# A two-layer transformer phase: two items in step, or one item's heads beside the gated layer of the item ahead

**Profile.** How to read it: one execution, slowest core, us unless ns; L and a number is a source line. 1 busy time by engine, 2 the same in 40 slices (tenths; PEclk the granted TensorE clock), 3 DMA queues, 4 the chain that set the end, 5 groups by cost and what they waited for, 6 DMA issues and landing times.

```text
span 2268.7 us, 36346 instructions
## 1 busy us (share of the span) xinstructions
PE 1752.2 (77%) x10600; PEld 1439.1 (63%) x10600; DVE 1398.9 (62%) x4003; ACT 873.2 (38%) x2215; POOL 758.8 (33%) x680
## 2 busy tenths in 40 slices
PE   6688764116637579899899898887989989989888
PEld 6566554115425466777686776775677777777677
DVE  2368876774116677567558558557756755855855
ACT  2233211001201148248337436534824733733652
POOL 1023321302742265125216306416513521530640
PEclk8588875555878789899899899998999989989999
DMA  6264414102544420010010010031001001001001
GB/s 223 87 189 136 139 49 128 38 0 77 103 58 168 161 63 20 20 39 20 19 39 20 10 48 20 11 106 31 20 20 39 20 19 39 20 10 48 20 10 47
DMA packets 128403, 132.41 MB, mean 58 GB/s; under 512 B 33672, under 2 KB 118448, under 8 KB 127184
## 3 DMA queue, kind: packets, MB, share of 16 engines
q1 hardware_dynamic: 85968, 79.43, 11.7%
q10 hardware_dynamic: 36096, 42.08, 5.4%
q0 software_dynamic: 6144, 8.52, 2.3%
HBM read 82.60 MB, written 47.42 MB: 57 GB/s over the span
## 4 chain that ended last, share of the span: by engine, by line
PE 36%; issue 9%; DVE 8%; POOL 7%; ACT 3%; SPq 1%; ACTq 0%; DVEq 0%; DMA 0%; POOLq 0%; PEldq 0%
PE layer_bank L124 10%; PE layer_bank L125 10%; PE layer_bank L126 10%; POOL layer_rden L1543 3%; PE layer_bank L1929 2%; ACT layer_scores L1849 2%; POOL layer_qkT_r L1550 2%; PE layer_bank L2021 1%; POOL layer_qkT L1545 1%; PE layer_bank L2033 1%; DVE layer_o L1675 1%; POOL layer_o L1554 1%; PE layer_bank L1980 1%; DVE layer_o L1676 1%; DVE layer_scores L1616 1%
## 5 line engine op out<-in xcount | busy, mean ns | idle before, releaser
L1534 POOL TENSOR_TENSOR layer_along_t<-layer_along_t,layer_scores 128x1024 f32<-128x1024 f32 x64 | 174.0, 2719 | 349.6 <-DVE layer_scores L1617 344.1
L1849 ACT ACTIVATE layer_scores<-layer_scores,layer_nmax 128x256 f32<-128x256 f32 (+1 forms) x512 | 240.6, 476 | 19.9 <-DVE layer_nmax L1701 18.2
L124 PE MATMUL layer_bank<-layer_wqkv_high,layer_hT 128*128 128x512 f32 x384 | 158.0, 411 | 37.8 <-DVE layer_wqkv_low_r L1601 27.4
L1885 ACT ACTIVATE layer_scores<-layer_bank,layer_b_g 128x512 f32<-128x512 f32 x96 | 66.0, 687 | 297.8 <-PE layer_bank L126 297.8
L1701 DVE CUSTOM_DVE_ANT_0 layer_scores<-layer_bank,layer_mask 128x256 f32<-128x256 f32 (+1 forms) x512 | 165.0, 387 | 19.5 <-PE layer_bank L2005 18.6
L124 PE MATMUL layer_bank<-layer_hT,layer_w_high 128*128 128x512 f32 x352 | 146.7, 417 | 31.5 <-DVE layer_oT L1690 31.5
L125 PE MATMUL layer_bank<-layer_wqkv_low_r,layer_hT 128*128 128x512 f32 x384 | 153.5, 400 | 0.0
L126 PE MATMUL layer_bank<-layer_wqkv_high,layer_oT 128*128 128x512 f32 x384 | 153.2, 399 | 0.0
L2033 PE MATMUL layer_bank<-keep_ident,layer_scores 128*128 128x128 f32 x896 | 129.0, 288 | 31.0 <-DVE layer_o L1676 27.5
L125 PE MATMUL layer_bank<-layer_oT,layer_w_high 128*128 128x512 f32 x352 | 145.8, 414 | 0.0
L126 PE MATMUL layer_bank<-layer_hT,layer_w_low_r 128*128 128x512 f32 x352 | 145.7, 414 | 0.0
(11 more groups left out here) (318 smaller groups left out, 4695.5 us busy)
## 6 DMA issues: line engine op xcount, KB each, us to landing
layer_y<-y SPq DMA_DIRECT2D x18, 512.0 KB, 3.8
mlstm_m<-running_max SPq DMA_DIRECT2D x8, 1024.0 KB, 8.6
layer_along_t<-x SPq DMA_DIRECT2D x16, 512.0 KB, 4.1
y<-layer_o ACTq DMA_DIRECT2D x16, 512.0 KB, 3.3
out<-layer_along_t ACTq DMA_DIRECT2D x16, 512.0 KB, 5.5
expert_rows<-router_row ACTq DMA_DIRECT2D x8, 528.0 KB, 4.6
nrm_ctx<-ctx SPq DMA_DIRECT2D x8, 512.0 KB, 7.4
nrm_x<-x SPq DMA_DIRECT2D x8, 512.0 KB, 7.9
```

Source lines behind the costliest of these rows:

```text
L124: nc.tensor.matmul(out, wh, dh, start=start, stop=False)
L1534: nc.gpsimd.tensor_tensor(T1[i][:], T1[i][:], T2[i], ALU.add).then_inc(*roped.up())
L1849: ins = nc.scalar.activation(x, x, ACT.Exp, bias=nmax[k % RB][:, w:w + 1], scale=-1.0, accum_out=sums[k // 2 % COUPLE_BUFS][:, w, k % 2:k ...
```

**Starting point.**

| what | value |
|---|---|
| time, median of 3 | 2275.66 us |
| time of the profiled execution | 2270.43 us |
| span of its profile | 2268.7 us |
| TensorE busy (matmul) | 1752.2 us, 77% |
| VectorE busy | 1398.9 us, 62% |
| ScalarE busy | 873.2 us, 38% |
| GpSimd busy | 758.8 us, 33% |
| mean granted TensorE clock | 0.861 |

**Computes.**

```python
def _layer(x, wqkv, qs, ksc, wo, lg, lb, w1, b1, w2, b2):
    h = shift_token(x)                       # half of the channels come one token late
    q, k, v = jnp.split(h @ wqkv, 3, axis=-1)            # 8 heads of 64
    q, k = l2norm(q) * qs, l2norm(k) * ksc
    q, k = rotary_xpos(q, k)
    o = local_attention(q, k, v)             # windows of 128 see themselves and the one before
    x = x + o @ wo
    h = shift_token(x)
    h = (h - mu) / jnp.sqrt(var + 1e-05) * lg + lb
    a, g = jnp.split(h @ w1 + b1, 2, axis=-1)            # 682 each
    return x + (a * gelu(g)) @ w2 + b2
for l in range(2):
    x = _layer(x, ...)
out = x3 + tanh(g_ffn[1]) * x
```

**Modification.** The two items of a turn no longer run in step. The phase is now 17 written-out stages with no loop. Stage i does the q/k/v tiles and the heads of item i (the front) and, woven between them on every engine, the output projection, the normalization and the gated layer of item i - 1 (the back). Stage 0 has a front only and stage 16 a back only; items 8 to 15 are the second layer, so that the back of the last item of layer one lies beside the front of the first item of layer two. Weights of the second layer are loaded one matrix at a time as soon as the last user in layer one is through, and split at three places of the schedule. The "late" half of the channels is copied out of PSUM by ScalarE instead of being held there; buffers of hidden parts lie in the values' tile; bias and residual are added by GpSimd ahead of the last products; the output leaves in one store from SyncE's queue. The sum of work per item on TensorE is the same. The three functions of activation (square root, Gelu, exponential) now alternate inside a stage.

TensorE's order, cut from the diff (`-` before, `+` after):

```diff
-                with pe.Fori(0, LAYERS) as l:
-                    with pe.Fori(0, PAIRS) as p:
-                        for m in range(M8):
-                            ... q, k, v of tile m (of both items)
-                            if m >= TLAG:
-                                turn_heads(m - TLAG)
-                        for k in range(U + VLAG):
-                            ... scores, weighted values, turned probabilities, inverses of 16 heads
-                            if k == WO_AT:
-                                times_wo(0)
-                            if k == LATE_AT:
-                                shift_late(0)
-                            if k == NT_AT:
-                                turn_normed(0)
-                        times_w1(0, HIDDEN_PARTS[0])
-                        times_wo(1)
-                        times_w1(0, HIDDEN_PARTS[1])
-                        shift_late(1)
-                        times_w1(0, HIDDEN_PARTS[2] + HIDDEN_PARTS[3])
-                        turn_normed(1)
-                        times_w2(0)
-                        times_w1(1, range(MH))
-                        turn_y(t, False)
-                        times_w2(1)
+                turn_y(0)
+                for i in range(ITEMS + 1):
+                    b, front, back = i - 1, i < ITEMS, i > 0
+                    if front: tile(i, 0)
+                    if back:  times_wo(b)
+                    if front: tile(i, 1)
+                    if back:  shift_late(b)
+                    if front: tile(i, 2); turn_heads(i, 0); tile(i, 3); turn_heads(i, 1)
+                    if back:  turn_normed(b)
+                    if front: turn_heads(i, 2)
+                    if back:  times_w1(b, 0)
+                    if front: turn_heads(i, 3)
+                    if back:  times_w1(b, 1)
+                    if front: scores(i, 0)
+                    if back:  times_w1(b, 2)
+                    if front: scores(i, 1); turn_probs(i, 0)
+                    if back:  times_w1(b, 3); times_w1(b, 4)
+                    if front: turn_inverses(i, 0); weigh(i, 0); scores(i, 2); turn_probs(i, 1)
+                    if front: scores(i, 3); turn_inverses(i, 1); weigh(i, 1)
+                    if back:  times_w1(b, 5)
+                    if front: turn_probs(i, 2); turn_inverses(i, 2); weigh(i, 2); turn_probs(i, 3)
+                    if back:  times_w2(b, 0)
+                    if i + 1 < ITEMS: turn_y(i + 1)
+                    if front: turn_inverses(i, 3)
+                    if back:  times_w2(b, 1)
+                    if front: weigh(i, 3)
```

ScalarE's order from the turned heads on, in the same form:

```diff
+                    if back:  high_nT(b)
+                    if front: turned_heads(i, 2)
+                    if back:  gates(b, 0)
+                    if front: turned_heads(i, 3)
+                    if back:  gates(b, 1); hidden_high(b, 0); gates(b, 2); hidden_high(b, 1)
+                    if front: exponents(i, 0); exponents(i, 1)
+                    if back:  hidden_high(b, 2)
+                    if front: exponents(i, 2); turned_probs(i, 0); exponents(i, 3); turned_probs(i, 1)
+                    if back:  gates(b, 3); gates(b, 4); hidden_high(b, 3)
+                    if front: keep_inverses(i, 0)
+                    if back:  hidden_high(b, 4)
+                    if front: high_oT(i, 0); turned_probs(i, 2); turned_probs(i, 3)
+                    if front: exponents(i, 4); exponents(i, 5); keep_inverses(i, 1)
+                    if front: exponents(i, 6); high_oT(i, 1); exponents(i, 7); turned_probs(i, 4); turned_probs(i, 5)
+                    if back:  gates(b, 5); hidden_high(b, 5)
+                    if front: keep_inverses(i, 2); high_oT(i, 2); turned_probs(i, 6); turned_probs(i, 7)
+                    if i + 1 < ITEMS: high_hT(i + 1)
+                    if front: keep_inverses(i, 3)
+                    if i == B - 1: raise_weights(1, "wqkv")
+                    if i in (0, B): raise_weights(i // B, "wo"); raise_weights(i // B, "w1")
```

Here `gates` is Gelu, `exponents` the exponentials of one head, and `tile`, at the head of each stage, has the square roots. VectorE's order around the step from normalization to the gated layer:

```diff
+                    if front: tile(i, 2)
+                    if back:  normalize(b)
+                    if front: tile(i, 3); invert(i, 3)
+                    if back:  affine(b)
+                    if front: scale_queries(i, 3)
+                    if back:  low_nT(b); hidden_whole(b, 0); hidden_whole(b, 1); hidden_low(b, 0)
+                    if front: scores(i, 0)
```

More of the change, by code:

```diff
@@ L1269, with __init__, up, now @@
 PAIRS_H = INNER // P
-SMALL, TABLES = 16 * 7, 16 * 4
 FAR = -3.0e38
[L1274 to L1282, removed]
+ITEMS = LAYERS * B
+class Tally:
+    def __init__(self, sem):
+        self.sem, self.n = sem, 0
+    def up(self, by=1):
+        self.n += by
+        return self.sem, by
+    def now(self):
+        return self.sem, self.n
+    def at(self, k):
+        return self.sem, k
+class Line:
+    def __init__(self, banks, groups, full, emptied):
+        self.banks, self.names, self.who = banks, [g for g, _ in groups], dict(groups)
+        assert len(self.who) == len(groups)
+        self.index = {g: i for i, g in enumerate(self.names)}
+        self.rank, count = {}, {}
+        for g, w in groups:
+            count[w] = count.get(w, 0) + 1
+            self.rank[g] = count[w]
+        self.full = Tally(full)
+        self.emptied = {w: Tally(emptied(w)) for w in count}
+    def bank(self, name):
+        return self.banks[self.index[name] % 8]
+    def before(self, name):
+        i = self.index[name]
+        return self.moved(self.names[i - 8]) if i >= 8 else None
+    def filled(self, name):
+        assert self.full.n == self.index[name], name
+        return self.full.up()
+    def ready(self, name):
+        return self.full.at(self.index[name] + 1)
+    def out(self, name):
+        t = self.emptied[self.who[name]]
+        assert t.n == self.rank[name] - 1, name
+        return t.up()
+    def moved(self, name):
+        return self.emptied[self.who[name]].at(self.rank[name])
 def layer_phase(nc, A, K):
@@ L1291, in layer_phase @@
     two = range(STREAMS)
[L1292 to L1303, removed]
+    RB, TR, TB, COUPLE_BUFS = 4, 3, 2, 4
+    hidden_names = lambda m: ("g", "a") if m < MH - 1 else ("ga",)
     with R.stack:
@@ L1391, in layer_phase @@
[L1391 to L1398, removed]
@@ L1424, in layer_phase @@
[L1424 to L1433, removed]
+        groups = [(("hT", 0, k), "V") for k in range(KD)]
@@ L1486, in _ @@
+                for s in two:
+                    sp.wait_ge(stored[s], 16 * ITEMS // 2)
             @block.gpsimd
@@ new lines, in add_residual @@
+                def add_residual(b):
+                    s = b % 2
+                    hold(pool, K.pool_passed, *yb2.at(b + 1))
+                    nc.gpsimd.tensor_scalar(YB[s][:], YB[s][:], tg[:, 0:1], None, ALU.mult).then_inc(*pstep.up())
+                    pool.wait_ge(*pstep.now())
+                    pool.wait_ge(x3_in, 16 * (b - B + 1))
+                    nc.gpsimd.tensor_tensor(YB[s][:], YB[s][:], X3, ALU.add).then_inc(*resid.up())
+                scale_tables(0)
+                for i in range(ITEMS + 1):
+                    b, front, back = i - 1, i < ITEMS, i > 0
+                    if back:
+                        low_oT(b, 3)
+                    if front:
+                        add_rotated(i, 0)
+                        scale_keys(i, 0)
+                        add_rotated(i, 1)
+                    if back:
+                        invert_deviation(b)
+                    if front:
+                        scale_keys(i, 1)
+                        for m in (2, 3):
+                            add_rotated(i, m)
+                            scale_keys(i, m)
+                    if back:
+                        add_b2(b)
+                    if i == 0:
+                        split_w2(0)
+                    if b == B:
+                        split_w2(1)
+                    if i == B - 1:
+                        scale_tables(1)
+                    if front:
+                        spread_inverses(i, 0)
+                        spread_inverses(i, 1)
+                        low_oT(i, 0)
+                    if back and b >= B:
+                        add_residual(b)
+                    if front:
+                        spread_inverses(i, 2)
+                        low_oT(i, 1)
+                        spread_inverses(i, 3)
+                        low_oT(i, 2)
@@ L1778, in _, with raise_weights, high_hT @@
             @block.scalar
             def _(act):
+                def raise_weights(l, name):
+                    W, loads, parts = weights[name]
+                    act.wait_ge(win[name], loads * (l + 1))
+                    for c in parts:
+                        ins = nc.scalar.activation(W[0][:, :, c], W[2][:, :, c], ACT.Copy)
+                    ins.then_inc(*whigh[name].up())
+                def high_hT(i):
+                    for k in range(KD):
+                        name = ("hT", i, k)
+                        act.wait_ge(*line.ready(name))
```

(126 more changed lines are left out.)

1143 lines of the change are left out of this document (586 added, 557 removed).

**Effect.** The edit cost 6.6% of the run time.

The changed kernel takes 2425.83 us (median; 2421.12 to 2428.95), the kernel before 2275.58 us beside it: the ratio is 1.066, 95% interval 1.0634 to 1.0687, so the change costs 150 us. The prediction was 2170 us, on the other side.

The account below looks back on a forecast made before the run. TensorE was taken to bound the phase: products start at 812 us, then stage 0 takes 50 us, fifteen full stages of 84 us take 1260 us and the back alone 48 us, giving 2170 us; range 2095 to 2240 us.

Parts of the forecast that it names:

- What bounds the phase: In the changed phase TensorE sets the pace: busy 160.46 us of a two-item turn of 180 us.
- The bare work of 76 us per item: TensorE's work per item in the changed phase without gaps or slow clock, put near 76 us.
- the gaps per stage: TensorE's gaps, about 19.5 us per two-item turn before, get another item's work to hide behind, but do not all vanish.
- the 8 us: Expected gaps and slow clock in each full stage, 8 us, making 84 us in all.
- the ends: Stage 0, a front alone, takes 50 us from 812 us; the back alone at the end takes 48 us.
- the step into the gated layer still waits: VectorE, already busy 37.93 of 44 us in the tile part, also gets the other item's statistics and normalization there.
- The clock: TensorE's granted clock, 0.94 before, cost some 8 to 10 us per two-item turn.
- the sum: Phase from 812 us: stage 0 50 us, fifteen full stages 1260 us, back alone 48 us, ending at 2170 us.
- The table loads: Alternating activation functions need about six loads per stage against three per turn, nearly 6 us more ScalarE work per item.
- The other side: Coupled in-order queues and extra table loads let ScalarE and VectorE hold TensorE: stage 92 us, time 2290 us; slower 0.11.

**Why the prediction was wrong.**

**What bounds the phase: right.** TensorE was named as the engine that sets the pace, with gaps and a lowered clock as the only thing to win. In the changed kernel it is full at full clock wherever nothing holds it (26.00 of 26 us at clock 1.00 in one stretch), and the best variant of a stage still needs 79.4 us of it. The bare work of 76 us per item was right as well: TensorE is busy for 83.8 us in the stage from 1268.9 to 1368.0 us, 15.8 us of them at half clock, which makes 75.9 us at full clock.

**The step that failed: the gaps per stage.** The prediction gave a stage 76 us of bare work and 8 us of gaps and slow clock, 84 us. The stage took 99.3 us. In place of the 8 us there were 15.3 us of gaps and 7.9 us that the slow clock cost, 23 us; the granted clock was 0.88 over the stage, against 0.94 before. Over fifteen stages this is 230 of the 257 us between the predicted end and that of the profile; the rest is the ends, where the front alone ended at 872 us in place of 862 and the back alone took about 66 us in place of 48. The prediction did name the place, "the step into the gated layer still waits" for VectorE, and then priced it as if the wait would shrink. It grew: the wait in front of the first hidden product went from 3.9 us once in two items to 5.8 us for each item, and two more waits of 2.7 and 1.5 us stood ahead of it. The kernel before had 14 us per item of gaps and slow clock (half a turn of 90 us less 76); that another item's work would bring them to 8 us was taken without walking through the queues at this place.

**The main cause of the slowdown is the order of the queues at that step, VectorE's above all.** To reach the gated layer, an item needs normalization, transposes, scale and shift, and low parts, which go back and forth between VectorE and TensorE; this is the join of the two chains. The change set two of the other item's tiles between these steps in VectorE's queue, each some 4.6 us long. In TensorE's queue there was almost nothing beside them: it had raced through the tiles, and the heads it could have turned waited for VectorE too. For 14 us per stage VectorE was busy for 13.6 us and TensorE for 4.0 us. With only the order changed at this step on every engine (normalization ahead of tile 2, low parts ahead of tile 3, two hidden parts ahead of the last two tiles' turned heads), and the same work, the kernel took 2309 us: the stage fell from 99.3 to 91.5 us, the wait from 5.8 to 2.9 us, and the ratio from 1.066 to 1.0176. That is 110 of the 150 us. How much of it is VectorE's order alone was not measured; that VectorE's comes first is read from its 13.6 busy us of 14 and from the three waits, all on VectorE.

**The clock was counted too small.** Gaps that stand together cost twice: within and behind the 14 us the granted clock was 0.50 for 17 us, the last 5 us of them full of work. With 42 products per stage whose results are not used put into the gaps the clock over the stage was 0.98 and the kernel 35 us faster, although it did more. It overlaps with the 110 us: with the order changed, the clock over the stage was 0.94 in place of 0.88. So the two are not to be added.

**GpSimd was left out of the sum.** The change set the addition of the second bias into the same 14 us, where it stretched one VectorE operation from 0.68 to 2.77 us. With this addition moved away alone, the kernel was 28 us faster and the wait 3.7 us in place of 5.8 us. This too is a part of the loss at the join and not an addition to it: in the kernel with the order changed the two operations no longer met (0.69 us for VectorE's). The Trainium skill ("SBUF — State Buffer", section "SBUF: two separate sides") says that VectorE, in an operation with two SBUF inputs, and GpSimd, in one that reads SBUF, use a shared pair of ports, that the one that starts first has it for its whole instruction, and that the other is blocked meanwhile. The trace agrees: GpSimd's operation started 0.13 us before VectorE's, and VectorE's ended 0.56 us after it, where it needs 0.68 us by itself.

**The table loads: right in kind and size.** Six per stage and about 6 us more ScalarE work were forecast; there were 92 loads of 1283 ns in place of 24, and ScalarE was busy for 52.8 us per item in place of 45.3. They cost 47 us with the join as it was and 44 us with the join in order, in both cases measured by putting the identity in Gelu's place, which left 32 loads. The same replacement in the kernel before moved nothing (0.999). By the Trainium skill ("ScalarE: Activation LUTs", section "Table sets: the hidden batching unit") functions come in named sets, each with one expensive function, and a change of set is a load. The same page (section "What ACT_TABLE_LOAD costs") gives 1283 ns for a load, which is what the records show, and 1380 ns for a drain besides, which they do not: a load from 1339.87 us had the next Gelu behind it at 1341.16 us. The size of the loads was right; their cost was hidden in the 8 us. How they reached TensorE is seen in part: its waits for ScalarE hardly changed (4.6 to 4.1 us per stage), and of the 47 us by which fourteen stages became shorter 39 us were TensorE's busy time, 1126 us in place of 1165, at a granted clock of 0.91 in place of 0.88. The stretch at half clock at the join was 13.7 us in place of 17.1, and one of the two of 3.4 us behind it was gone. Why the loads bring these about stays open. The replacement also takes Gelu's own evaluation away, but the mean of 688 ns for a gate only became 684 ns.

**What the idea was worth.** With both costs away, the overlapped stage took 88.8 us against 90 us for half a turn, and the kernel 0.9981 of the time before, where the kernel before with the same replacement took 0.999: nothing gained. With Gelu kept, the best order tried is still 1.8% slower than the kernel before (1.0176). The 9.75 us of gaps per item that were to be hidden (half of a turn's 19.5) were not hidden even with both costs away: 88.8 - 79.4 = 9.4 us of the stage are still gaps. Fifteen stages won 18 us in that variant, and its ends cost 73 + 66 us for one item's work, 49 us more than half a turn. What paid for them is, besides the 18 us, what the kernel before loses at its own start and end and at the change of layer, where a turn took 194 us in place of 180.

**The other side, as the prediction put it**, was that two coupled chains with the extra loads make a stage 92 us and the time 2290 us. The mechanism was in the main the one measured, with VectorE holding TensorE for 10.0 us of a stage and ScalarE for 4.6 us, and its size was again too small: 99.3 us and 2426 us. The chance given to slower, 0.11, rested on the 8 us.

What stays open: whether another order could bring the stage near TensorE's bare work. Only one other order of this step was tried, and the waits for the exponentials (2.3 us) and turned probabilities (2.3 us) were left as they were.

**What to carry to other kernels.**

When two independent chains are overlapped on in-order engines, look at each hand-over: does the engine that is waited for serve the waiting chain first? Here the order at one of them was worth 110 us. Walk through both queues at the place of the largest wait and ask what stands between its steps: two foreign tiles of 4.6 us there turned a 3.9 us wait into 10 us of waits and 17 us at half clock. Count also what the interleaving makes alternate (activation functions, 44 to 47 us here) and what it puts beside what (GpSimd against VectorE, 28 us), before the hidden gaps are booked as gain. And count the ends: here they took 139 us or more for one item's work.

**What the runs showed of the hardware.**

- A VectorE operation with two SBUF inputs (128x512, 0.68 us alone) took 2.77 us when a GpSimd addition of 2.34 us began 0.13 us before it, and 0.68 us when that addition was moved. A VectorE operation on 128x16 with one input, 0.16 to 0.17 us elsewhere, took 0.83 us beside another GpSimd addition and ended within 0.05 us of it.
- TensorE was full for 33 us at a granted clock of 1.00; then came gaps of 2.7, 1.5 and 5.8 us with only short transposes between them. The clock fell to 0.50 in the first gap and stayed there through 5.4 us of full work behind the last. With the gaps filled with products whose results were not used the clock was 1.00 in the same place and 0.98 over the stage, and the kernel was 35 us faster with 15 x 42 products more.
- The load of another activation table took 1283 ns each time, and where nothing else was waited for the next activation started right at its end (load from 1339.87 us, Gelu at 1341.16 us).
